# Shared feed-forward of a fused four-layer kernel: six batches normalised ahead of the exponential, a third buffer for one group, rows and tables in another order

## What was changed

Ahead of the second layer TensorE gets four extra products of 512 columns whose result nobody reads, behind a wait for the thirteenth backtracking step from the end, and one more ahead of the first expansion. Batches 3, 4 and 5 are normalised ahead of the second square root; group 2 has a buffer of its own in the memory of the expansion (`xn_ring`, `XSLOT`). The third turn comes ahead of the first hidden product. Three pairs of banks serve the hidden products in turn at first (`h_banks`), the first two row products stand together behind the fourth hidden product (`ROWS`), and the last ones alternate between two banks (`z_bank`). Counts, words and inversions have other places. The first gathered group is waited for tile by tile, and its hidden products start between the turns.

```diff
--- before.py
+++ after.py
@@ -718,6 +718,11 @@
+            pe.wait_ge(s_ve, 3 * B)
+            pe.wait_ge(s_bt, 3 + C - 13)
+            for _ in range(4):
+                pe.matmul(dps[0][:, :], ident, cst[:, 0:2 * S], start=True, stop=True)
             for i in range(2):
@@ -910,8 +915,11 @@
     gT = [arena[:, 2048 + 512 * g:2560 + 512 * g].rearrange("p (u n) -> p u n", u=U0) for g in range(2)]
-    PATHS, XRING = 6, 2
+    PATHS = 6
+    XSLOT = (0, 1, 2, 0, 1, 0, 1, 0)
     path = [ebuf[:, S * v:S * v + S] for v in range(PATHS)]
+    xn_ring = ring[0:2] + [ebuf[:, 2048:3072].rearrange("p (u d) -> p u d", d=D)]
     away = [ebuf[:, S * (PATHS + v):S * (PATHS + v + 1)] for v in range(2)]
@@ -935,7 +943,20 @@
     bank = [k["banks"][:, u, :] for u in range(8)]
-    turned_ps, index_ps, h_ps, z_ps = bank[0], bank[2], bank[3:7], bank[7]
+    turned_ps, index_ps = bank[0], bank[2]
+    def h_banks(m):
+        first = 1 if m == 2 else 3 if m == 0 or m > 1 and m % 2 else 5
+        return bank[first:first + 2]
+    ROWS = [()] * 3 + [(0, 1)] + [(m - 2,) for m in range(4, 2 * NF)]
+    Z_LAST = 2 * NF - 3
+    def z_bank(j):
+        return bank[1] if j == 1 else bank[0] if j >= Z_LAST and (j - Z_LAST) % 2 == 0 else bank[7]
     ex_ps, lot_ps = bank[3:7], (bank[2], bank[7])
@@ -951,12 +972,14 @@
     lot = [b * len(LOTS) // B for b in range(B)]
-    TURNED = ((2,), (3,), (4,), (5,), (6,), (7, 8), (9,), (10, 11), (12,), (13, 14), (15,))
+    TURNED = ((3,), (4,), (5,), (6,), (7,), (8, 9), (10,), (11, 12), (13,), (14, 15))
+    NORMALS = ((6,), (7,), (8,), (9,), (10,), (11,), (12, 13), (), (14, 15))
     s_e, s_idx = sem("e_e"), sem("e_idx")
...
     s_tile, s_word = sem("e_tile"), sem("e_word")
-    xn_out = [sem(f"e_xn_out{v}") for v in range(XRING)]
+    xn_out = [sem(f"e_xn_out{v}") for v in range(3)]
     x_in = [k["sem"](f"e_x_in{v}") for v in range(RING)]
+    x_first = [k["sem"](f"e_x_first{u}") for u in range(U0)]
     y_out, s_yo = k["y_out"], k["s_yo"]
@@ -982,7 +1005,7 @@
             sp.wait_ge(s_xn, 4 * g + 4)
-            sp.dma_start(xn_dram[512 * g:512 * g + 512, :].rearrange("(t p) d -> p t d", p=P), ring[g % XRING]).then_inc(xn_out[g % XRING], 16)
+            sp.dma_start(xn_dram[512 * g:512 * g + 512, :].rearrange("(t p) d -> p t d", p=P), xn_ring[XSLOT[g]]).then_inc(xn_out[XSLOT[g]], 16)
         for old in k["old_sems"]:
@@ -998,8 +1021,8 @@
-        for v in range(XRING):
-            pool.wait_ge(xn_out[v], 16 * (NG // XRING))
+        for v in range(3):
+            pool.wait_ge(xn_out[v], 16 * XSLOT.count(v))
         pool.wait_ge(s_tp, B)
@@ -1010,7 +1033,8 @@
                 pool.indirect_dma_start(out=ring[n % RING][:, u, :], out_offset=None, in_=xn_dram,
-                                        in_offset=bass.IndirectOffsetOnAxis(ap=gidx[:, t:t + 1], axis=0)).then_inc(x_in[n % RING], 16)
+                                        in_offset=bass.IndirectOffsetOnAxis(ap=gidx[:, t:t + 1], axis=0)
+                                        ).then_inc(x_in[n % RING] if n else x_first[u], 16)
@@ -1031,12 +1055,13 @@
             act.wait_ge(s_nrm, lot[b] + 1)
-            if g >= XRING:
-                act.wait_ge(xn_out[g % XRING], 16 * (g // XRING))
-                act.wait_ge(s_tp, 2 * (g - XRING + 1))
+            if XSLOT[g] in XSLOT[:g]:
+                act.wait_ge(xn_out[XSLOT[g]], 16 * XSLOT[:g].count(XSLOT[g]))
+                act.wait_ge(s_tp, 2 * max(h + 1 for h in range(g) if XSLOT[h] == XSLOT[g]))
             for i in range(TPB):
                 t = TPB * b + i
-                act.activation(ring[g % XRING][:, TPB * (b % 2) + i, :], xres[:, t, :], ACT.Identity, scale=rstd[:, t:t + 1],
+                act.activation(xn_ring[XSLOT[g]][:, TPB * (b % 2) + i, :], xres[:, t, :], ACT.Identity, scale=rstd[:, t:t + 1],
                                bias=nmr[:, t:t + 1]).then_inc(s_xn, 1)
@@ -1063,7 +1088,12 @@
         turned_out(1)
+        normal(3)
+        turned_out(2)
+        normal(4)
+        normal(5)
         root(1)
+        turned_out(3)
         act.wait_ge(s_max, 1)
@@ -1073,29 +1103,28 @@
                 act.wait_ge(s_gsh, 2 * (g - 1) + i + 1)
-            act.activation(ssh[i], h_ps[2 * i][:, :], ACT.Silu, bias=bs13[:, 0, i:i + 1]).then_inc(s_si, 1)
+            act.activation(ssh[i], h_banks(2 * g + i)[0][:, :], ACT.Silu, bias=bs13[:, 0, i:i + 1]).then_inc(s_si, 1)
             act.wait_ge(s_h1, g * 4 + 2 * i + 2)
-            act.activation(gsh[g % 2][i], h_ps[2 * i + 1][:, :], ACT.Identity, bias=bs13[:, 1, i:i + 1]).then_inc(s_si, 1)
-        def shared_out(g, q):
-            act.wait_ge(s_zp, g * 2 + q + 1)
-            act.copy(xT[:, g, q * 512:(q + 1) * 512], z_ps[:, :]).then_inc(s_z, 1)
-        for g in range(NF):
-            for i in range(KD):
-                n = 2 * g + i
-                turns = TURNED[n] if n < len(TURNED) else ()
-                hidden(g, i)
+            act.activation(gsh[g % 2][i], h_banks(2 * g + i)[1][:, :], ACT.Identity, bias=bs13[:, 1, i:i + 1]).then_inc(s_si, 1)
+        def shared_out(j):
+            act.wait_ge(s_zp, j + 1)
+            act.copy(xT[:, j // 2, j % 2 * 512:(j % 2 + 1) * 512], z_bank(j)[:, :]).then_inc(s_z, 1)
+        for n in range(2 * NF):
+            turns = TURNED[n] if n < len(TURNED) else ()
+            hidden(n // 2, n % 2)
+            if n:
                 for b in turns[:1]:
                     turned_out(b)
-                if g:
-                    shared_out(g - 1, i)
-                for b in turns[1:]:
-                    turned_out(b)
-                for b in TURNED[n + 1] if n + 1 < len(TURNED) else ():
-                    normal(b)
-        for q in range(2):
-            shared_out(NF - 1, q)
+            for j in ROWS[n]:
+                shared_out(j)
+            for b in turns[1:]:
+                turned_out(b)
+            for b in NORMALS[n] if n < len(NORMALS) else ():
+                normal(b)
+        for j in range(2 * NF - 2, 2 * NF):
+            shared_out(j)
@@ -1157,44 +1186,61 @@
                     ins = pe.transpose(turned_ps[:, kb * 256 + i * P:kb * 256 + (i + 1) * P],
-                                       ring[g % XRING][:, 2 * c + i, kb * P:(kb + 1) * P], ident)
+                                       xn_ring[XSLOT[g]][:, 2 * c + i, kb * P:(kb + 1) * P], ident)
             ins.then_inc(s_tp, 1)
+        pe.matmul(bank[1][:, :], ident, cst[:, 0:512], start=True, stop=True)
         for b in range(14):
...
         turn(1)
+        turn(2)
         pe.wait_ge(s_add, B)
...
         def hidden(g, i):
+            m = 2 * g + i
             pe.wait_ge(s_xT, 2 * g + 2)
+            if m == 2:
+                pe.wait_ge(s_scored, 1)
             for j, w in enumerate((ws1, ws3)):
-                if g:
-                    pe.wait_ge(s_si, (g - 1) * 4 + 2 * i + j + 1)
+                if m >= 3:
+                    pe.wait_ge(s_si, 2 * (m - 3 if m <= 4 else m - 2) + j + 1)
                 for kb in range(KD):
-                    ins = pe.matmul(h_ps[2 * i + j][:, :], w[:, kb, i * P:(i + 1) * P], xT4[:, g, kb, :],
+                    ins = pe.matmul(h_banks(m)[j][:, :], w[:, kb, i * P:(i + 1) * P], xT4[:, g, kb, :],
                                     start=(kb == 0), stop=(kb == KD - 1))
...
         def shared_rows(g, q2):
+            n = 2 * g + q2
             pe.wait_ge(s_gsh, 2 * g + 2)
-            if g * 2 + q2:
-                pe.wait_ge(s_z, g * 2 + q2)
+            if n == 0:
+                pe.wait_ge(s_scored, 1)
+            elif n == 1:
+                pe.wait_ge(s_si, 5)
+            elif n == 2:
+                pe.wait_ge(s_z, 1)
+            elif n == Z_LAST:
+                pe.wait_ge(s_xT, B)
             else:
-                pe.wait_ge(s_scored, 1)
+                pe.wait_ge(s_z, n if n < Z_LAST else n - 1)
             for q in (2 * q2, 2 * q2 + 1):
                 for i in range(KD):
-                    ins = pe.matmul(z_ps[:, (q % 2) * D:(q % 2 + 1) * D], gsh[g % 2][i][:, q * P:(q + 1) * P], ws2[:, i, :],
+                    ins = pe.matmul(z_bank(n)[:, (q % 2) * D:(q % 2 + 1) * D], gsh[g % 2][i][:, q * P:(q + 1) * P], ws2[:, i, :],
                                     start=(i == 0), stop=(i == KD - 1))
...
             pe.wait_ge(s_mask, 1)
+            pe.wait_ge(s_si, 6)
+            pe.wait_ge(s_z, 2)
             pe.matmul(rank_ps[:, :], cst[:, C_TRI:C_TRI + P], mask.rearrange("p t e -> p (t e)"), start=True, stop=True)
@@ -1212,8 +1258,8 @@
-        hidden_then = {(3, 1): (words, 0), (4, 0): (2,), (4, 1): (4,), (5, 0): (6,)}
-        rows_then = {(1, 0): (counts,), (2, 1): (1,), (3, 0): (3,), (3, 1): (5,), (4, 0): (7,)}
+        hidden_then = {(2, 1): (counts,), (4, 1): (2,), (5, 0): (4,), (5, 1): (6, 7)}
+        rows_then = {(3, 0): (words, 0, 1), (3, 1): (3,), (4, 0): (5,)}
@@ -1226,36 +1272,38 @@
-        for g in range(NF):
-            for i in range(KD):
-                n = 2 * g + i
```

(46 more changed lines are left out.)

## What the kernel has to compute

```python
    x = x + _L0_xattn_ref(ctx_1024, _layernorm(x, axis=-1))
    x = x + _L0_ffn_ref(_layernorm(x, axis=-1), L0_ffn_gate_w, ...)
...
    # inside _L0_ffn_ref: 16 experts, 2 of them for each row
        weights, idx = _gate(xf, gate_w, gate_b)
        combine = (jax.nn.one_hot(idx, E, dtype=xf.dtype) * weights[..., None]).sum(1)
        h1 = jnp.einsum('td,edi->tei', xf, We1) + be1
        h3 = jnp.einsum('td,edi->tei', xf, We3) + be3
        h = jax.nn.silu(h1) * h3
        yo = jnp.einsum('tei,eid->ted', h, We2) + be2
        y = jnp.einsum('te,ted->td', combine, yo)
        z = jax.nn.silu(xf @ ws1 + bs1) * (xf @ ws3 + bs3) @ ws2 + bs2
        return (y + z).reshape(shape)
...
    x = x + _L1_xattn_ref(_layernorm(x, axis=-1), ctx_1024, ...)
    x = x + _L1_ffn_ref(_layernorm(x, axis=-1), ...)
```

## Baseline

| | |
|---|---|
| median of 3 runs | 961.9 us (961.75 to 967.83) |
| profiled execution, its own time | 966.08 us |
| span of its profile | 964.2 us |
| TensorE busy (PE) | 866.2 us, 90% |
| VectorE busy (DVE) | 630.5 us, 65% |
| ScalarE busy (ACT) | 411.4 us, 43% |
| GpSimd busy (POOL) | 324.7 us, 34% |
| mean granted clock of TensorE | 0.902 |
| first expansion of the second layer | 220.82 us |
| hidden products of the shared feed-forward | 251.6 to 328.2 us |
| first transposes of gathered rows | 337.86 us |

### One profiled run, no edit

One profiled execution on the slowest core, in us unless ns is written; L12 is line 12 of the kernel. 1 busy time (PEld: TensorE's weight loads), 2 busy tenths in 40 slices (PEclk: granted clock), 3 DMA queues, 4 the chain that ended last, 5 costly groups with the idle time before them and its releaser, 6 DMA issues. The chain is left out here.

```text
span 964.2 us, 17422 instructions
## 1 busy us (share of the span) xinstructions
PE 866.2 (90%) x5090; PEld 722.5 (75%) x5090; DVE 630.5 (65%) x1816; ACT 411.4 (43%) x1128; POOL 324.7 (34%) x347
## 2 busy tenths in 40 slices
PE   0782999998799899999979999987999999999995
PEld 0552776667456599999568888854999999999994
DVE  6897888995989657776678888776333433433431
ACT  1580222226756466665254554501434334334331
POOL 7000000000013777762444543016343443444431
PEclk9895565656989999999979999989999999999998
DMA  8013222414611256555446662245111111111100
GB/s 253 13 35 96 45 56 45 79 35 163 257 56 44 66 155 180 174 176 130 128 139 232 230 228 67 106 181 177 65 45 36 35 43 37 35 43 37 35 23 17
DMA packets 62014, 96.30 MB, mean 100 GB/s; under 512 B 18837, under 2 KB 50108, under 8 KB 60470
## 3 DMA queue, kind: packets, MB, share of 16 engines
q1 hardware_dynamic: 37087, 52.91, 17.5%
q0 software_dynamic: 10688, 29.27, 10.7%
q10 hardware_dynamic: 14148, 13.02, 4.4%
HBM read 63.67 MB, written 28.51 MB: 96 GB/s over the span
## 5 line engine op out<-in xcount | busy, mean ns | idle before, releaser
L2298 PEld LDWEIGHTS f_bank<-small,ctx_sb 128*128 128x128 f32 x1248 | 145.5, 192 | 3.9 <-issue 1.0
L2298 PE MATMUL f_bank<-small,ctx_sb 128*128 128x128 f32 x1248 | 145.9, 275 | 1.6 <-ACT small L2223 1.6
L2313 PE MATMUL f_bank<-l_w,ctx_sb 128*128 x624 | 141.0, 379 | 0.0
L2401 DVE TENSOR_TENSOR xres<-f_bank,f_b 128x256 f32<-128x256 f32 x39 | 16.6, 425 | 168.6 <-PE f_bank L2313 168.6
L2313 PEld LDWEIGHTS f_bank<-l_w,ctx_sb 128*128 128x128 f32 x624 | 115.6, 190 | 14.2
L2223 ACT ACTIVATE small<-f_bank,f_lgb 128x128 f32<-128x128 f32 x78 | 31.5, 453 | 167.1 <-PE f_bank L2286 167.1
L1614 POOL DMA_INDIRECT rows<-ys,slot x64 | 64.0, 1000 | 85.4 <-DVE xres L1831 42.0
L2177 POOL DMA_INDIRECT out<-xres,f_row_out x39 | 39.2, 1005 | 156.2 <-DVE xres L2404 156.2
L1265 PEld LDWEIGHTS banks<-l_w 128*128 128x128 f32 x640 | 76.1, 195 | 1.0
L1265 PE MATMUL banks<-l_w 128*128 128x128 f32 x640 | 76.2, 278 | 0.0
L995 POOL IOTA l_mean<- 128x32 uint32 x1 | 0.2, 157 | 200.4 <-POOLq L342 200.4
(11 more groups left out here) (374 smaller groups left out, 1839.1 us busy)
## 6 DMA issues: line engine op xcount, KB each, us to landing
l_w<-in_l_w SPq DMA_DIRECT2D x13, 1024.0 KB, 9.8
ys<-arena SPq DMA_DIRECT2D x20, 512.0 KB, 3.4
xres<-in_x SPq DMA_DIRECT2D x4, 1024.0 KB, 10.8
l_w<-in_w ACTq DMA_DIRECT2D x1, 4096.0 KB, 12.1
xn<-rows SPq DMA_DIRECT2D x8, 512.0 KB, 2.9
xr<-xres SPq DMA_DIRECT2D x8, 512.0 KB, 3.5
l_w<-in_l_w SPq DMA_DIRECT2D x1, 3072.0 KB, 11.1
l_w<-in_w ACTq DMA_DIRECT2D x1, 2048.0 KB, 16.9
```

Source lines behind the costliest of these rows:

```text
L2298: ins = pe.matmul(bank[4 * u + f // 4][:, (f % 4) * P:(f % 4 + 1) * P], w1_now[:, kb, f * P:(f + 1) * P], xT[u][:, kb, :], start=(kb == 0) ...
L2313: ins = pe.matmul(bank[4 * u + RES][:, 0:D], hT[u][:, f, :], flat2(flat2b(w2[:, f:f + 1, bass.ds(e, 1), :])), start=(f == 0), stop=(f == F ...
```

## Timing with the edit

Run time went down by 0.6%.

| | before | changed |
|---|---|---|
| median | 964.17 us (8 runs) | 956.34 us (8 runs, 953.53 to 966.53) |
| ratio | | 0.994, 95% interval 0.9913 to 0.9968 |
| profiled execution: span | 964.2 us | 958.3 us |
| mean granted clock in it | 0.902 | 0.909 |

The kernel is 0.6% faster, about 5.8 us (3.1 to 8.4 us by the interval), where 9.8 us were forecast. The quotient of the two medians would be 0.992; all gains here go by the ratio that has the interval. When the same pair was run again later, the ratio was 0.9937 (0.9915 to 0.996).

What follows compares the result with a forecast made beforehand. TensorE was taken to bound the shared feed-forward. Gains of 6.4 us (first layers), 2.2 us (end) and 1.2 us (ahead of the stage) sum to 9.8 us: 961.9 - 9.8 = 952.1 us, range 946 to 959 us.

Steps and rivals of the forecast that it cites:

- 6.4 us in the first layers of the shared feed-forward: First layers of the shared feed-forward: 4.84 us of TensorE waits and 2.87 us of slow clock go, less a 1.3 us wait.
- 2.2 us at its end: End of the stage: alternating result banks remove 0.77 us, waiting for the first gathered tile alone most of 2.26 us.
- 1.2 us ahead of it: Ahead of the stage: fillers delay transposes by up to 3.2 us, first expansions may run fast; net 1.2, -3 to +5 us.
- I put at a 1.3 us wait: First layers: TensorE's fifth turn still needs a copy behind the exponential and the first four activations, a 1.3 us wait.
- The 2.87 us of slow clock: First layers: the hidden product behind the wait takes 6.47 us where a later one takes 3.60; this 2.87 us goes.
- Counts come earlier, so VectorE's table chain keeps pace: First layers of the shared feed-forward: earlier counts let VectorE's table chain keep pace; no size of its own given.
- The way to the other side: Slow fillers delay the path 3.2 us, clock stays low, moved tables make gathers late: all 9.8 us lost too, 965 us.

## Review

### Why the prediction was wrong by four microseconds

The forecast was 952.1 us, 9.8 us less than before: 6.4 us in the first layers of the shared feed-forward, 2.2 us at its end, 1.2 us ahead of it. The change is worth 0.6% (ratio 0.994, interval 0.9913 to 0.9968), about 5.8 us. In the profiled pair it is 1.0 us up to the first hidden product, 3.9 us from there to the last one, 0.4 us up to the transposes of the second gathered group, and 0.7 us behind them.

**The cause of the gain.** By the profiles most of it comes from the first layers of the shared feed-forward. With more batches (256 rows each) normalised ahead and with other result banks, three hidden products run in a row, and the waits of 3.97 and 0.87 us ahead of the third have gone. From the first to the last hidden product it is 69.2 us and, in a second profile, 66.6 us, where the kernel before has 73.1 us; some 1.0 us of this is work that was only moved out of the stretch (one turn of 0.44 us ahead of it, two small inversions of 0.57 us behind it). This part was not run alone. With everything of the change but the extra products ahead of the second layer (the fillers) the kernel took 0.9979 (0.9947 to 1.0012) of the time before, so the division of the whole gain between them and the rest is not shown.

**The step that failed: "I put at a 1.3 us wait".** The prediction counted one new wait of TensorE, for the fifth turned copy, which ScalarE makes behind the exponential and four activations, at 1.3 us. It was 3.31 us, and 3.16 us in the second profile. Between those activations ScalarE normalises batch 6 into the buffer of group 0 (a group is two batches); the store to memory that empties this buffer was issued at 248.1 us and landed 14.2 us later, so ScalarE stood still for 1.83 us. The prediction took the buffer to be free and priced no DMA. What held the store were the loads of expert weights, issued on ScalarE at 236.2 to 237.5 us. With the loads issued behind the second square root the store landed after 2.9 us, the wait was 1.38 and 1.36 us in two profiles, 65.2 us lay between first and last hidden product, and the kernel took 0.9888 (0.987 to 0.9907) of the time before, beside the changed kernel's 0.9937 (0.9915 to 0.996) on the same chip. So 1.3 us was the right size for ScalarE's work alone; what was missing is the store. The place of the loads is the main cause of the missing gain: with them moved the kernel gains 10.8 us (1 - 0.9888 of 963.8 us), 4.7 us more than the changed kernel beside it. That this equals the forecast is in part luck, as its term for the end was too large (below).

The store's share of the 4.7 us is less sure than its mechanism. In the stretch of the hidden products the late loads bring 1.2 to 1.4 us against two profiles with a fast fourth product (66.6 us, and 66.4 us with the wait filled), and 4.0 us against the one with a slow product. Ahead of it they bring 0.5 to 0.8 us by another way: in the changed kernel ScalarE issues the loads between two marks that TensorE waits for (1.00 us at 239.21 us), and with late loads this wait is gone. Another edit that took batch 6 out of the way, by normalising it one step later, cut TensorE's wait to 0.38 us, and yet its ratio was 0.9967 (0.9938 to 0.9996); its one profile, at 967.68 us among the slowest of ten executions, has a new wait of 3.14 us for VectorE's choice of experts, and why its median did not gain is open.

**The buffer was late because expansions became faster.** In four profiles with fillers the first expansion took 1.13 us (1.86 us in one of them) where it took 2.07 us without, and the store followed the first of the loads by 11.9 us; it then took 14.0 to 14.3 us to land. Without fillers it followed by 14.8 us and took 11.5 us, landed 0.8 us before batch 6 took the buffer, and TensorE's wait was 1.38 us. In the kernel before it followed by 16.4 us and took 8.2 us. So the sooner the store came behind the loads, the more of them was left in front of it. In the DMA view of 225 to 275 us of the kernel before one sees how unlike the two are:

```profile
q10 hardware_dynamic: 432, 8.39, 41.7%
q1 hardware_dynamic: 1344, 1.20, 7.9%
```

Columns: packets, MB, share of 16 engines. The loads (q10) move 19 KB in a packet, the stores (q1) under 1 KB. In the changed kernel the store landed about when the last load did: 237.07 us and 24.5 us give 261.6 us, the store came at 262.3 us.
**The 2.87 us of slow clock.** The kernel before had one hidden product of 6.47 us behind its wait, and the prediction counted all of the 2.87 us over a fast one as gained. In one profile of the changed kernel the product behind the wait took 6.01 us, at 1.2 GHz (mean granted clock 0.58), so only 0.46 us of it were gained; in the other, behind a wait of 3.16 us, it took 3.60 us at 2.4 GHz. With the wait filled by products that nobody reads it took 3.60 us too, and the ratio of 0.9933 (0.9912 to 0.9953) was that of the changed kernel. So this term differs between executions; how many of them have the slow product two profiles do not show. The Trainium skill, "TensorE: Matmul & The Clock Gate", section "Part 1: The HAM clock gate", says that the number of slow products at the start of one and the same kernel differs between runs; these two profiles, with 6.01 and 3.60 us for one product in mid-kernel, are in line with it.

**"Counts come earlier, so VectorE's table chain keeps pace".** In the profiled pair they did not: 284.92 us for 284.45 us before, as TensorE had lost time at the wait and in the slow product. In the second profile, without the slow product, they came 31.3 us behind the first hidden product, 32.9 us before. The index was ready no earlier either. The timeline of VectorE, before and then after:

```profile
325.21 0.20 DVE L1419 TENSOR_SCALAR e_gidx<-arena 128x80 uint32<-128x80 int32 x1
```

```profile
324.41 1.24 DVE L1474 TENSOR_SCALAR e_gidx<-arena 128x80 uint32<-128x80 int32 x1
```

Before, the gathers waited for GpSimd's last gating product (329.21 to 330.59 us) and started at 330.76 us; now they wait for the index and start at 326.51 us. The last hidden product is 4.9 us ahead, the gathers only 4.25 us.

**The end, forecast at 2.2 us.** Alternating result banks were to remove a wait of 0.77 us (the trace before has two of them, at 330.90 and 333.63 us), and waiting for the first gathered tile alone most of 2.26 us. The transposes of the first tile did come earlier, but the eight gathers of the first two groups are issued one each 1.25 us, and TensorE meets them again at the second group. Done alone in the kernel before, this part brought 2.8 us at the first tile and 1.1 us at the second group; inside the change the stretch from the last hidden product to the second group is 18.9 us for 19.25 us, with 0.57 us of inversions moved into it. The term was over-sized by 1 to 2 us. In whole time its worth is not shown (1.0001, 0.9961 to 1.0041).

**The fillers, forecast at 1.2 us net, from -3 to +5 us.** In the profiled pair the first hidden product came 1.0 us earlier: 3.5 us were lost at the transposes and more than that won back, mostly by expansions of 1.13 us for 2.07 us. The delay is above the 3.2 us that were put as the most, as TensorE was free only at 216.3 us, for 214.8 us before; the net of 1.2 us held in this pair. The fillers start when TensorE is done with the first layer, and they end ahead of transposes that wait for VectorE's backtrack. From the end of the backtrack to the first hidden product it took 29.0 us where TensorE was done 8.7 us ahead of VectorE, 32.7 us where it was 1.6 us ahead, and 36.8 us where it was 2.1 us behind; without fillers it was 33.4, 32.0 and 31.8 us. So with fillers a late end of TensorE's first layer costs time, where the kernel before had 3.26 us of slack. Without them the kernel took 0.9979 (0.9947 to 1.0012) of the time before; how much they bring in the median stays open.

**The way to the other side** (slow fillers, a low clock through the expansions, and late gathers, together 965 us) was not taken: in the profiled pair the first expansion already took 1.13 us, and the gathers started 4.25 us earlier. One part of it came true in that pair, the fall of the clock behind the new wait.

### What to carry to other kernels

When work is moved ahead through more buffers, price what empties each buffer: look up the store's time from issue to landing, and which large transfer is in flight when it is issued. A large load that nobody needs soon can go behind the small stores that somebody waits for; then look which later store it meets (here that of group 3, which took 16.6 us and cost TensorE no wait). An earlier first use of gathered rows is worth only what is left at the point where the pace of the gathers binds again, here the second group (1.1 of 2.8 us), so read the gain there.

### What the runs showed that was not expected

- A store of 512 KB took 2.9 us to land on its own and 14.2 us when issued 11.9 us behind 8 MB of loads from another queue; it landed with the last of them.
- The same wait of TensorE, 3.16 and 3.31 us, was followed by 2.4 GHz in one execution and by 1.2 GHz in the other (3.60 and 6.01 us for the same product).
- Normalising batch 6 one step later removed TensorE's wait (0.38 us), as moving the loads did in part (1.38 us), but the kernel was no faster than the changed one (0.9967, 0.9938 to 0.9996). In its profile, one of its slowest executions, TensorE waited 3.14 us for VectorE and ran at half the clock behind it.
- Moving the loads also took their issue out from between two marks on ScalarE, and with it a wait of TensorE of 1.00 us.
